# Layer 1's linear map with zero-mean outputs, two deviations from sums of squares, and new queue orders for the last half unit

## Chip, cores and metric

One Trainium2 chip, all 8 of its cores. Each core works on its own 16 of the 128 batches; the cores exchange nothing. The metric is the device time of the slowest core in microseconds.

## What is computed

Two layers of a graph attention over x (128 batches, 128 nodes, H = 384) with an adjacency matrix per batch; then the result is added to x and normalised.

```python
h = x
for l in range(2):
    u_left  = einsum('bih,bjh->bij', h, h @ W_left[l].T) / sqrt(H)
    u_right = einsum('bih,bjh->bij', h, h @ W_right[l].T) / sqrt(H)
    u = u_left on and above the diagonal, u_right below it, masked by adj
    p = exp(u) * adj;  attention = p / (sum(p, axis=2) + 1e-10)
    h_lin = h @ W_lin[l].T + b_lin[l]
    ctx = attention @ h_lin
    h = relu((ctx - mean(ctx)) / (std(ctx, ddof=1) + 1e-3) * ln_a[l] + ln_b[l])
out = layernorm(x + h, eps=1e-5)
```

## The kernel before

A core's 16 batches form 4 quads of 4. A unit is one layer of one quad, so there are 8 units; in order (layer, quad): (0,0) (0,1) (0,2) (1,0) (0,3) (1,1) (1,2) (1,3). The last one, u = 7, is called LAST. It is cut finer than the others, into batches 0 and 1 and then 2 and 3 ("half units"). Every engine has its own queue, written out by hand, and semaphores order them against each other.

Matmuls run in three passes, since each fp32 operand is split into a high and a low part: hi x hi, hi x lo, lo x hi. ScalarE (ACT) makes the high parts by a rounding copy, and VectorE (DVE) or GpSimd (POOL) the low parts by a subtraction.

In a unit PE runs six groups of `sides` (h times W_left and W_right, through a ring of four PSUM banks `ps_r`), `linear` for each batch (the same ring), `scores` (into `ps_u`) and, in the next unit, `context` (the unnormalised p times h_lin, into `ps_c`). A column of ones beside h_lin gives the sum of p. In LAST, `scores` of batches 2 and 3 are followed by `linear(3)`, `context(2)` and `context(3)`, which end PE's queue. There the bias of batch 3's linear map is added by two matmuls with `bias_hi` and `bias_lo` (L553, L554).

Between `scores` and `context` the softmax runs: `select_scores`, `mask_scores` on DVE, `exponentials` on ACT, `attention` on DVE (times adj), `attention_high` on ACT and `attention_low` on DVE (L931, `p_lo`).

The layer's normalisation: `layer_stats` (bn_stats, L943), `layer_moments` (bn_aggr L949, and `eps_s` L954 from the sum of p), `deviation` on POOL (variance to the power 0.5, L1242), `layer_den` (L963), `layer_scale` (reciprocal, L970), `layer_bias` (L977). Then in layer 1 one of two paths: on ACT and POOL (`normalise` L768, `scale_a` L1253, `shift_b` L1258), or on DVE (`scale_a` L999, which subtracts the mean and multiplies by ln_a, and `affine` L1007). `add_residual` (DVE L1021, POOL L1265) applies the relu and adds x; in LAST, for batches 0 and 1, ACT's `relu_out` (L759) goes ahead of POOL's addition. The output's normalisation: `output_stats` (L1029), `output_moments` (L1038), `output_rstd` on POOL (power -0.5, L1248), `output_bias` (L1045), and `output_norm` or `end_norm` (ACT L746, L752; DVE L1051), then a store.

Layer 1's weights are loaded and split at the end of unit 0's `sides` (`weights_high` ACT L692, `weights_low` DVE L874); the raw linear weights (kind 2) lie in the buffer `y[1]`, which unit 1's context overwrites later. In the last half unit, ACT ends batches 0, 1 and 2 and DVE ends batch 3; SP issues all four stores (L476).

Of the kernel before, what the change touches and what calls it, by code (L numbers as in the profile page):

```python
# [25 lines left out]
P = 128  # L26
QB = 4


def gnn_attention_resnorm_kernel(nc, x_nat, x0_t, x_t, adj_pair, w0_flat, w1_side, w_lin_t, rows, cols, out):  # L30
# [21 lines left out]
    DDOF = float(np.sqrt(H / (H - 1.0)))  # L52
# [96 lines left out]
    with ctx:  # L149
# [54 lines left out]
        sd, eps_s, den, k_ln = (pair(n, [P, QB]) for n in ("sd", "eps_s", "den", "k_ln"))  # L204

# [125 lines left out]
        eps_done, den_done, k_done = sem("eps_done"), sem("den_done"), sem("k_done")  # L331
        nb_done, z_done, turned, relu_done = sem("nb_done"), sem("z_done"), sem("turned"), sem("relu_done")
# [16 lines left out]
        END_ORDER = [0, 1, 2, 3]  # L349

        ACT_ENDS, DVE_ENDS = [0, 1, 2], [3]
# [6 lines left out]
        POOL_RES, DVE_RES = [0, 1], [2, 3]  # L358
# [26 lines left out]
        def _(sp):  # L385
# [85 lines left out]
            for b in END_ORDER:  # L471
                if b in ACT_ENDS:
                    sp.wait_ge(act_end_norm_done, ACT_ENDS.index(b) + 1)
                else:
                    sp.wait_ge(dve_end_norm_done, DVE_ENDS.index(b) + 1)
                sp.dma_start(out_q[NQ - 1, :, b, :], y[LAST % 2][:, b, 0:H]).then_inc(out_stored, 16)  # L476
# [4 lines left out]
        def _(pe):  # L481
# [93 lines left out]
            def context(u, b):  # L575
# [16 lines left out]
                else:  # L592
# [4 lines left out]
                    if u == LAST and b >= 2:  # L597
                        pe.wait_ge(lin_lo_last_done, b - 1)
                    else:
                        pe.wait_ge(lin_lo_done, QB * u + b + 1)  # L600
# [59 lines left out]
        def _(act):  # L660
# [29 lines left out]
            def weights_high(l, kind):  # L690
                act.wait_ge(w_loaded[l, kind], 16)
                nc.scalar.activation(w_hi(l, kind), raw_w[kind], ACT.Copy).then_inc(w_hi_done, 1)  # L692
# [19 lines left out]
            def bias_high():  # L712
                act.wait_ge(tab_loaded, 16)
# [41 lines left out]
            def relu_out(b):  # L755

                n = LAST % 2
                act.wait_ge(pool_affine_done, path_count(LAST, b, True))
                nc.scalar.activation(y[n][:, b, 0:H], y[n][:, b, 0:H], ACT.Relu).then_inc(relu_out_done, 1)  # L759

            def normalise(u, b):
                n = u % 2
                if (u, b) == (LAST, 0):
# [5 lines left out]
                                     scale=k_ln[n][:, b:b + 1]).then_inc(act_z_done, 1)  # L769

# [9 lines left out]
            for u in range(LAST):  # L780
                for k in groups(u):
# [18 lines left out]
                if u == 1:  # L800
                    bias_high()
                linear_high(u, 2)
                linear_high(u, 3)

# [46 lines left out]
        @block.vector  # L851
        def _(dve):
# [31 lines left out]

            def linear_sum(u, b):
                if b == 0 and before(u, layer(u)) == 0:
                    dve.wait_ge(tab_loaded if layer(u) else bias0_loaded, 16)
# [7 lines left out]
            def linear_low_last(b):  # L895

                u = LAST
# [47 lines left out]
            def layer_moments(u, i):  # L945
# [4 lines left out]
                last.then_inc(mv_done, 1)  # L950

                part = slice(bs.start, bs.stop)
                sums = context_of(u, bs.start, slice(H, H + 1)) if u == LAST else y[n][:, part, H]
# [3 lines left out]
            def layer_den(u, i):  # L957
# [5 lines left out]
                nc.vector.scalar_tensor_tensor(den[n][:, part], sd[n][:, part], DDOF, eps_s[n][:, part],  # L963
                                               ALU.mult, ALU.add).then_inc(den_done, 1)
# [7 lines left out]
            def layer_bias(u, i):  # L972
# [4 lines left out]
                nc.vector.scalar_tensor_tensor(nb_ln[n][:, part], mv[n][:, part, 0], -1.0, k_ln[n][:, part],  # L977
                                               ALU.mult, ALU.mult).then_inc(nb_done, 1)
# [16 lines left out]
            def scale_a(u, bs):  # L995
                n = u % 2
                for b in bs:
                    dve.wait_ge(mv_done, norm_count(u, norm_part_of(u, b)))
# [11 lines left out]
            def add_residual(u, bs):  # L1010
# [5 lines left out]
                for b in bs:  # L1016
# [4 lines left out]
                    nc.vector.scalar_tensor_tensor(y[n][:, b, 0:H], context_of(u, b, slice(0, H)), 0.0, residual(u)[:, b, :],  # L1021
# [19 lines left out]
            def output_bias(u, i):  # L1041
# [3 lines left out]
                nc.vector.scalar_tensor_tensor(nb_o[n][:, part], mv_o[n][:, part, 0], -1.0, rstd_o[n][:, part],  # L1045
                                               ALU.mult, ALU.mult).then_inc(nb_o_done, 1)
# [25 lines left out]
            for u in range(LAST):  # L1072
                v = u - 1
                for k in groups(u):
# [31 lines left out]
                if u == 0:  # L1106
                    for kind in range(3):
# [16 lines left out]
                if is_unit(v, 1):  # L1124
                    output_stats(v, 2)
                    output_stats(v, 3)
                    output_moments(v, 0)

# [46 lines left out]
            add_residual(v, [3])  # L1175
# [3 lines left out]
            output_stats(v, 3)  # L1179
            output_moments(v, 0)  # L1180
            sides_low(u, 10)
            linear_sum(u, 2)
            sides_low(u, 11)
            linear_low_last(2)
# [5 lines left out]
            output_bias(v, 0)  # L1190
            attention(u, 2)
            output_stats(u, 0)
            attention_low(u, 1)
            attention_low(u, 2)
            output_moments(u, 0)
            linear_low_last(3)
            layer_stats(u, 2)
            output_stats(u, 1)
            layer_moments(u, 2)
            layer_stats(u, 3)  # L1200
            scale_a(u, [2])
            layer_den(u, 2)
            layer_moments(u, 3)
# [177 lines left out]
```

## Time and profile before

| what | us |
|---|---|
| median of the runs shown (219.25 and 219.36) | 219.3 |
| the profiled execution's own time | 219.63 |
| its span on the slowest core | 217.6 |
| spans of the 8 cores | 216.6 to 217.6 |
| busy: PE, DVE, ACT, POOL | 205.1, 163.9, 112.8, 111.2 |

The span goes from a core's first to its last instruction. Times inside it are microseconds from its start. PE is TensorE (its matmuls overlap in the records, so starts matter more than durations), DVE is VectorE, ACT ScalarE, POOL GpSimd, and SP issues DMAs. A row of a timeline has start, duration, engine, line, operation, output<-inputs, shapes and, in brackets, the idle time before it with what ended it.

### The profile page before, as it was taken

What the parts mean: (1) busy time and instruction counts of PE and PEld (TensorE: products, weight loads), DVE (VectorE), ACT (ScalarE), POOL (GpSimd) and SP (SyncE); (2) the same over time, 40 slices, a digit from 0 to 9 for tenths busy, and PEclk for the clock granted to TensorE, in tenths of its full rate; (3) what the DMA queues carried; (4) which work ended last, traced back from release to release, by engine and by line L of the source; (5) the groups of instructions that cost most, each with busy time, mean ns of one, the idle gap of its engine ahead of it and who ended that gap; (6) DMA issues with size and microseconds to landing.
All of it is one profiled execution on the core that took longest, in us unless ns stands there. A gap on an engine that the chain in (4) does not pass through costs nothing.

```text
span 217.6 us, 3325 instructions; the slowest of 8 cores (216.6 to 217.6 us)
## 1 busy us (share of the span) xinstructions
PE 205.1 (94%) x1171; PEld 185.0 (85%) x1171; DVE 163.9 (75%) x359; ACT 112.8 (52%) x208; POOL 111.2 (51%) x117
## 2 busy tenths in 40 slices
PE   7899999999999999999999999999999999999920
PEld 3689987899888998899888998899888999999800
DVE  2539987479643885469689995669779999899994
ACT  3459616431648235530568325970468425853661
POOL 2005967362544513263329965074319916397932
PEclk9999999999999999999999999999999999999975
DMA  5999750300234002340124000550120036120033
GB/s 133 265 311 336 181 201 0 99 2 0 63 82 148 2 12 81 85 115 0 54 65 127 2 0 3 128 161 0 49 81 20 0 93 201 68 80 0 0 145 145
DMA packets 11408, 19.22 MB, mean 88 GB/s; under 512 B 1792, under 2 KB 8960, under 8 KB 11392
## 3 DMA queue, kind: packets, MB, share of 16 engines
q1 hardware_dynamic: 11104, 18.82, 29.2%
q10 hardware_dynamic: 288, 0.20, 0.4%
q8 instruction: 9, 0.15, 0.3%
q14 instruction: 7, 0.06, 0.1%
HBM read 12.72 MB, written 3.15 MB: 73 GB/s over the span
## 4 chain that ended last, share of the span: by engine, by line
PE 85%; DVE 8%; DMA 2%; issue 2%; ACT 1%; POOLq 0%; POOL 0%; ACTq 0%; DVEq 0%
PE ps_r L484 20%; PE ps_r L485 20%; PE ps_r L483 20%; PE ps_u L483 5%; PE ps_u L485 5%; PE ps_u L484 5%; DMA z_t<-w_flat 2%; PE ps_c L589 2%; PE ps_c L591 2%; PE ps_c L590 2%; PE ps_r L530 1%; DVE stat_o L1029 1%; DVE y L1021 1%; PE ps_r L537 1%; PE ps_r L539 1%
## 5 line engine op out<-in xcount | busy, mean ns | idle before, releaser
L882 DVE TENSOR_TENSOR g_lo<-ps_r,g_hi 128x512 fp32r<-128x512 f32 (+1 forms) x52 | 32.0, 624 | 29.5 <-ACT g_hi L700 29.5
L1231 POOL TENSOR_TENSOR lin_lo<-lin,lin_hi 128x384 fp32r<-128x384 f32 x30 | 33.8, 1132 | 37.3 <-ACT lin_hi L710 37.2
L484 PE MATMUL ps_r<-h_lo,ws_hi 128*128 128x512 f32 (+1 forms) x144 | 52.4, 364 | 0.0
L485 PE MATMUL ps_r<-h_hi,ws_lo 128*128 128x512 f32 (+1 forms) x144 | 52.3, 363 | 0.0
L483 PE MATMUL ps_r<-h_hi,ws_hi 128*128 128x512 f32 (+1 forms) x144 | 52.3, 363 | 0.0
L1226 POOL TENSOR_TENSOR h_lo<-h,h_hi 128x512 fp32r<-128x512 f32 x21 | 29.3, 1406 | 23.6 <-ACT h_hi L670 23.6
L700 ACT ACTIVATE g_hi<-ps_r 128x512 fp32r<-128x512 f32 (+1 forms) x52 | 28.0, 545 | 21.4 <-PE ps_r L485 21.0
L484 PE MATMUL ps_r<-wl_lo,h_hi 128*128 128x384 f32 x96 | 32.2, 335 | 0.0
L483 PE MATMUL ps_r<-wl_hi,h_hi 128*128 128x384 f32 x96 | 32.1, 335 | 0.0
L485 PE MATMUL ps_r<-wl_hi,h_lo 128*128 128x384 f32 x96 | 32.1, 335 | 0.0
L710 ACT ACTIVATE lin_hi<-lin 128x384 fp32r<-128x384 f32 x31 | 16.1, 523 | 28.4 <-DVE lin L893 28.3
L485 PEld LDWEIGHTS ps_r<-h_hi,ws_lo 128*128 128x128 f32 x144 | 27.1, 188 | 4.3
L483 PEld LDWEIGHTS ps_r<-h_hi,ws_hi 128*128 128x128 f32 x144 | 27.1, 188 | 3.6
L484 PEld LDWEIGHTS ps_r<-h_lo,ws_hi 128*128 128x128 f32 x144 | 27.1, 188 | 3.5
L483 PE MATMUL ps_u<-g_hi,h_hi 128*128 128x256 f32 x96 | 26.7, 278 | 0.0
L484 PE MATMUL ps_u<-g_lo,h_hi 128*128 128x256 f32 x96 | 26.5, 276 | 0.0
L485 PE MATMUL ps_u<-g_hi,h_lo 128*128 128x256 f32 x96 | 26.5, 276 | 0.0
L1242 POOL TENSOR_TENSOR sd<-mv,exponents 128x2 f32<-128x2 f32 (+2 forms) x14 | 10.8, 768 | 15.3 <-DVE mv L949 15.3
L483 PEld LDWEIGHTS ps_u<-g_hi,h_hi 128*128 128x128 f32 x96 | 18.0, 188 | 0.2
L484 PEld LDWEIGHTS ps_r<-wl_lo,h_hi 128*128 128x128 f32 x96 | 18.0, 188 | 0.1
L483 PEld LDWEIGHTS ps_r<-wl_hi,h_hi 128*128 128x128 f32 x96 | 18.0, 188 | 0.1
L719 ACT ACTIVATE ps_u<-ps_u 128x512 f32<-128x512 f32 (+2 forms) x10 | 4.9, 496 | 25.5 <-DVE ps_u L916 25.5
(112 smaller groups left out, 401.4 us busy)
## 6 DMA issues: line engine op xcount, KB each, us to landing
h<-z_t SPq DMA_DIRECT2D x64, 48.0 KB, 1.9
h<-x_t SPq DMA_DIRECT2D x3, 768.0 KB, 7.2
x_res<-x_nat SPq DMA_DIRECT2D x3, 768.0 KB, 6.1
out<-y SPq DMA_DIRECT2D x2, 768.0 KB, 4.6
y<-w_lin_t SPq DMA_DIRECT2D x2, 576.0 KB, 8.2
masks<-adj_pair SPq DMA_DIRECT2D x4, 256.0 KB, 3.4
adj_nat<-adj_pair SPq DMA_DIRECT2D x4, 256.0 KB, 4.3
h<-x_t SPq DMA_DIRECT2D x3, 256.0 KB, 5.9
```

The source lines that it names most:

```text
L483: pe.matmul(out_ap, a_hi, b_hi, start=first, stop=False)
L484: pe.matmul(out_ap, a_hi, b_lo, start=False, stop=False)
L485: return pe.matmul(out_ap, a_lo, b_hi, start=False, stop=last)
L589: pe.matmul(o, ps[0], lins[0], start=True, stop=False)
L590: pe.matmul(o[:, 0:H], ps[0], lins[1], start=False, stop=False)
L700: nc.scalar.activation(g_hi[:, m, bs.start:bs.stop, side * S:(side + 1) * S], group_bank(u, k, bs), ACT.Copy).then_inc(g_hi_done, 1)
L710: nc.scalar.activation(lin_hi[u % 2][:, b, 0:H], lin_sum(u, b), ACT.Copy).then_inc(lin_hi_done, 1)
L719: nc.scalar.activation(scores_of(u, bs), scores_of(u, bs), ACT.Exp, scale=INV_TEMPER).then_inc(exp_done, 1)
L882: nc.vector.tensor_tensor(g_lo[at], group_bank(u, k, bs), g_hi[at].bitcast(fp32), ALU.subtract).then_inc(g_lo_done, 1)
L1226: nc.gpsimd.tensor_tensor(split_chunk(h_lo, u, c), h32_chunk(u, c), split_chunk(h_hi, u, c).bitcast(fp32), ALU.subtract).then_inc(h_lo_don ...
L1231: nc.gpsimd.tensor_tensor(lin_lo[u % 2][:, b, :], lin32[:, b, :], lin_hi[u % 2][:, b, 0:H].bitcast(fp32), ALU.subtract).then_inc(lin_lo_do ...
L1242: nc.gpsimd.tensor_tensor(sd[n][:, part], mv[n][:, part, 1], exponents[:, 0, part], ALU.pow).then_inc(sd_done, 1)
```

## The change

1. **Zero-mean linear map.** Layer 1's W_lin^T has its mean over the 384 outputs subtracted from each row on the chip, in three steps of bn_stats, bn_aggr and a subtraction on DVE (`centre`), and the bias row is treated in the same way. Then the context of layer 1 has mean zero over its outputs, and the sum of its squares is (H - 1) times the variance. The weights' high and low parts of kind 2 are made in unit 1 rather than in unit 0, and the bias's in unit 2.
2. **Batches 2 and 3 of LAST.** Their bn_stats and bn_aggr go. ACT squares the context and sums the squares in one activation with an accumulator output (`square`), POOL takes the power of that sum, and DVE's `scale_a` is a plain product with ln_a.
3. **One-element forms.** `layer_den`, `layer_bias` and `output_bias` are one tensor_scalar per batch, with the second tensor as a per-partition scalar, in place of one scalar_tensor_tensor for several batches.
4. **Queues of the last half unit.** linear_low(2) goes from DVE to POOL; context(3) runs its last two passes in the other order; batch 2's relu goes to ACT and its residual addition to POOL; batch 2's end norm goes from ACT to DVE, after batch 3's; ACT issues the stores of batches 0 and 1; and DVE's, ACT's and POOL's orders are changed as below.

```diff
+    def squared(u, b):
+        return u == LAST and b >= 2
...
-        END_ORDER = [0, 1, 2, 3]
-        ACT_ENDS, DVE_ENDS = [0, 1, 2], [3]
+        END_ORDER = [0, 1, 3, 2]
+        ACT_ENDS, DVE_ENDS = [0, 1], [3, 2]
...
-        POOL_RES, DVE_RES = [0, 1], [2, 3]
+        POOL_RES, DVE_RES = [0, 1, 2], [3]
...
+                    if (u, b) == (LAST, QB - 1):
+                        pe.wait_ge(p_lo_done, part)
+                        pe.matmul(o, ps[1], lins[0], start=False, stop=False)
+                        pe.wait_ge(lin_lo_last_done, 1)
+                        pe.matmul(o[:, 0:H], ps[0], lins[1], start=False, stop=True).then_inc(ctx_done, 1)
+                        return
...
+            def square(u, b):
+                act.wait_ge(ctx_done, QB * u + b + 1)
+                if b > 2:
+                    act.wait_ge(ss_done, b - 2)
+                nc.scalar.activation(warm[:, 0:H], ctx_bank(b)[:, 0:H], ACT.Square,
+                                     accum_out=ss[:, b:b + 1]).then_inc(ss_done, 1)
...
+                    if u == 1 and k == HC:
+                        weights_high(1, 2)
...
-            relu_out(1)
             attention_high(u, 1)
             attention_high(u, 2)
             linear_high(u, 3)
+            square(u, 2)
+            relu_out(1)
+            square(u, 3)
             output_norm(v, [0])
             output_norm(v, [1])
+            relu_out(2)
             output_norm(v, [2])
             output_norm(v, [3])
-            end_norm(0)
-            end_norm(1)
-            end_norm(2)
+            for b in ACT_ENDS:
+                end_norm(b)
+                act.wait_ge(act_end_norm_done, ACT_ENDS.index(b) + 1)
+                act.dma_start(out_q[NQ - 1, :, b, :], y[LAST % 2][:, b, 0:H]).then_inc(out_stored, 16)
...
+            def centre(c):
+                rows = raw_w[2][:, c, :] if c < HC else b_lin[1]
...
+                nc.vector.bn_stats(centre_stat[:, c, :], rows).then_inc(centre_stats_done, 1)
+                dve.wait_ge(centre_stats_done, c + 1)
+                nc.vector.bn_aggr(centre_mv[:, c, :], centre_stat[:, c, :]).then_inc(centre_mv_done, 1)
+                dve.wait_ge(centre_mv_done, c + 1)
+                nc.vector.tensor_scalar(rows, rows, centre_mv[:, c, 0:1], None, ALU.subtract).then_inc(centred, 1)
...
-                nc.vector.scalar_tensor_tensor(den[n][:, part], sd[n][:, part], DDOF, eps_s[n][:, part],
-                                               ALU.mult, ALU.add).then_inc(den_done, 1)
+                for b in bs:
+                    last = nc.vector.tensor_scalar(den[n][:, b:b + 1], sd[n][:, b:b + 1], ROOT if squared(u, b) else DDOF,
+                                                   eps_s[n][:, b:b + 1], ALU.mult, ALU.add)
+                last.then_inc(den_done, 1)
...
+                    if u == 1 and k < HC:
+                        centre(k)
+                    if u == 1 and k == HC + 1:
+                        weights_low(1, 2)
...
-                    for kind in range(3):
+                    for kind in range(2):
                         weights_low(1, kind)
```

DVE's queue from the last half unit's scores on, after the change, with what stood there before on the right:

```
after                                        before
sides_low(9); add_residual(v,3)              add_residual(v,3) earlier, ahead of layer_scale(u,1)
sides_low(10); linear_sum(2)                 sides_low(9); output_stats(v,3); output_moments(v)
output_stats(v,3); sides_low(11)             sides_low(10); linear_sum(2); sides_low(11)
output_moments(v)                            linear_low_last(2)
select, mask (1), (2); attention(1), (2)     select, mask (1), (2); attention(1); output_bias(v); attention(2)
attention_low(1), (2); output_bias(v)        output_stats(0); attention_low(1), (2); output_moments(0)
linear_low_last(3); output_stats(0)          linear_low_last(3); layer_stats(2); output_stats(1)
eps(2); scale_a(2); output_moments(0)        layer_moments(2); layer_stats(3); scale_a(2); den(2)
den(2); scale(2); eps(3); affine(2)          layer_moments(3); output_moments(1); scale(2); scale_a(3)
scale_a(3); den(3); scale(3); affine(3)      affine(2); output_bias(0); den(3); add_residual(2); scale(3)
output_stats(1); output_moments(1)           output_bias(1); output_stats(2); affine(3)
add_residual(3); output_bias(0)              output_moments(2); add_residual(3); output_bias(2)
output_stats(3); output_bias(1)              output_stats(3); output_moments(3); end_norm(3)
output_moments(3); output_stats(2)
output_moments(2); end_norm(3); end_norm(2)
```

POOL's after: deviation(0), deviation(1), shift_b(v,3), scale_a(0), shift_b(0), scale_a(1), linear_low(2), output_rstd(v), shift_b(1), add_residual(0), deviation(2), add_residual(1), deviation(3), output_rstd(0), add_residual(2), output_rstd(1), output_rstd(3), output_rstd(2). Before, shift_b(v,3) stood ahead of the deviations and linear_low(2) and add_residual(2) were not in it.

## Rows read from the trace of the kernel before

**Rows 1.** The spans of the cores, with the mean granted TensorE clock.
```profile
core 7: 217.6 us, clock 0.981
```

**Rows 2.** The page's chain that ended last, as shares of the span by engine.
```profile
PE 85%; DVE 8%; DMA 2%; issue 2%; ACT 1%; POOLq 0%; POOL 0%; ACTq 0%; DVEq 0%
```

**Rows 3.** Busy time by stage: length, busy (x instructions) of PE, PEld, DVE, ACT, POOL; PEclk, DMA share, GB/s.
```profile
50.00:100.00 50.00, 50.00 (x283) 45.63 (x282) 33.19 (x68) 22.65 (x42) 21.16 (x20) 1.00 0.23 64
```

**Rows 4.** Timeline of PE, units 0 and 1, core 7.
```profile
33.07 0.39 PE L485 MATMUL ps_r<-h_hi,ws_lo 128*128 128x512 f32 x1
33.79 0.41 PE L589 MATMUL ps_c<-lin_hi,p_hi 128*128 128x386 f32 x1 [0.33 <-issue]
...
47.97 0.28 PE L483 MATMUL ps_u<-g_hi,h_hi 128*128 128x256 f32 x1
```

**Rows 5.** Timeline of DVE, units 0 and 1.
```profile
27.41 2.16 DVE L874 TENSOR_TENSOR wl_lo<-y,wl_hi 128x1152 fp32r<-128x1152 f32 x1
...
33.00 0.69 DVE L931 TENSOR_TENSOR p_lo<-ps_u,p_hi 128x512 fp32r<-128x512 f32 x1 [0.21 <-ACT p_hi L728]
...
44.47 0.69 DVE L882 TENSOR_TENSOR g_lo<-ps_r,g_hi 128x512 fp32r<-128x512 f32 x1 [1.35 <-ACT g_hi L700]
```

**Rows 6.** Timeline of PE, end of its queue.
```profile
205.74 0.34 PE L554 MATMUL ps_r<-bias_lo,row_mean 128*128 128x384 f32 x1
...
207.60 0.34 PE L603 MATMUL ps_c<-lin_hi,p_lo 128*128 128x386 f32 x1
```

**Rows 7.** Timeline of DVE from PE's end on.
```profile
206.76 0.51 DVE L899 TENSOR_TENSOR lin_lo<-ps_r,lin_hi 128x384 fp32r<-128x384 f32 x1
...
208.25 0.55 DVE L943 BATCH_NORM_STATS2 stat<-ps_c 128x6 f32<-128x384 f32 x1
208.72 0.60 DVE L999 SCALAR_TENSOR_TENSOR ps_c<-ps_c,mv,row_tab 128x384 f32<-128x384 f32 x1
...
209.54 0.11 DVE L970 RECIPROCAL k_ln<-den 128x1 f32<-128x1 f32 x1
...
210.09 0.61 DVE L1007 SCALAR_TENSOR_TENSOR ps_c<-ps_c,k_ln,row_tab 128x384 f32<-128x384 f32 x1
...
212.59 0.56 DVE L1021 SCALAR_TENSOR_TENSOR y<-ps_c,h 128x384 f32<-128x384 f32 x1
...
214.76 0.48 DVE L1051 TENSOR_SCALAR y<-y,mv_o,rstd_o 128x384 f32<-128x384 f32 x1 [0.66 <-POOL rstd_o L1248]
```

**Rows 8.** Timeline of POOL, and DVE's row that overlaps one of POOL's.
```profile
46.98 1.29 POOL L1226 TENSOR_TENSOR h_lo<-h,h_hi 128x512 fp32r<-128x512 f32 x1
47.05 1.24 DVE L963 SCALAR_TENSOR_TENSOR den<-sd,eps_s 128x4 f32<-128x4 f32 x1 [0.46 <-POOL sd L1242]
...
113.66 1.02 POOL L1253 TENSOR_TENSOR y<-y,row_tab 128x384 f32<-128x384 f32 x1 [2.10 <-ACT y L768]
113.82 0.89 DVE L954 TENSOR_SCALAR eps_s<-y 128x2 f32<-128x2 f32 x1
...
187.22 0.98 POOL L1242 TENSOR_TENSOR sd<-mv,exponents 128x2 f32<-128x2 f32 x1 [3.18 <-DVE mv L949]
...
204.65 1.99 POOL L1265 TENSOR_TENSOR y<-y,h 128x384 f32<-128x384 f32 x2
...
209.55 0.55 POOL L1242 TENSOR_TENSOR sd<-mv,exponents 128x1 f32<-128x1 f32 x1 [0.64 <-DVE mv L949]
```

**Rows 9.** Timeline of ACT, its last high part.
```profile
206.12 0.49 ACT L710 ACTIVATE lin_hi<-ps_r 128x384 fp32r<-128x384 f32 x1
```

**Rows 10.** Groups of ACT's instructions by form: count, busy us, mean ns, idle before.
```profile
L740 ACT ACTIVATE y<-ps_c 128x385 f32<-128x385 f32 x28 | 13.8, 495 | 1.7 <-PE ps_c L591 1.4 <-issue 0.3
L670 ACT ACT_TABLE_LOAD x1 | 1.3, 1283 | 1.7 <-PEq L1374 1.7
```

**Rows 11.** DMA issues by destination: count, KB each, median us to landing.
```profile
out<-y SPq DMA_DIRECT2D x2, 384.0 KB, 2.5
out<-y SPq DMA_DIRECT2D x4, 192.0 KB, 1.9
```

More of the change, by code:

```diff
@@ L976, in layer_bias @@
                 dve.wait_ge(k_done, norm_count(u, i))
-                nc.vector.scalar_tensor_tensor(nb_ln[n][:, part], mv[n][:, part, 0], -1.0, k_ln[n][:, part],
-                                               ALU.mult, ALU.mult).then_inc(nb_done, 1)
+                for b in bs:
+                    last = nc.vector.tensor_scalar(nb_ln[n][:, b:b + 1], mv[n][:, b, 0:1], -1.0, k_ln[n][:, b:b + 1],
+                                                   ALU.mult, ALU.mult)
+                last.then_inc(nb_done, 1)
             def normalise(u, bs):
@@ L1044, in output_bias @@
                 dve.wait_ge(rstd_o_done, out_count(u, i))
-                nc.vector.scalar_tensor_tensor(nb_o[n][:, part], mv_o[n][:, part, 0], -1.0, rstd_o[n][:, part],
-                                               ALU.mult, ALU.mult).then_inc(nb_o_done, 1)
+                for b in bs:
+                    last = nc.vector.tensor_scalar(nb_o[n][:, b:b + 1], mv_o[n][:, b, 0:1], -1.0, rstd_o[n][:, b:b + 1],
+                                                   ALU.mult, ALU.mult)
+                last.then_inc(nb_o_done, 1)
             def end_norm(b):
@@ L1106, in _ @@
                 if u == 0:
-                    for kind in range(3):
+                    for kind in range(2):
                         weights_low(1, kind)
@@ L1127, in _ @@
                     output_moments(v, 0)
+                if u == 1:
+                    centre(HC)
             u, v = LAST, LAST - 1
@@ L1174, in _ @@
             layer_den(u, 1)
-            add_residual(v, [3])
             layer_scale(u, 1)
@@ L1178, in _ @@
             sides_low(u, 9)
-            output_stats(v, 3)
-            output_moments(v, 0)
+            add_residual(v, [3])
             sides_low(u, 10)
             linear_sum(u, 2)
+            output_stats(v, 3)
             sides_low(u, 11)
-            linear_low_last(2)
+            output_moments(v, 0)
             select_scores(u, 1)
@@ L1189, in _ @@
             attention(u, 1)
-            output_bias(v, 0)
             attention(u, 2)
-            output_stats(u, 0)
             attention_low(u, 1)
             attention_low(u, 2)
-            output_moments(u, 0)
-            linear_low_last(3)
-            layer_stats(u, 2)
-            output_stats(u, 1)
[L1199 to L1203, printed above, removed]
+            output_bias(v, 0)
+            linear_low_last()
+            output_stats(u, 0)
+            layer_eps(u, 2)
+            scale_a(u, [2])
+            output_moments(u, 0)
+            layer_den(u, 2)
+            layer_scale(u, 2)
+            layer_eps(u, 3)
+            affine(u, [2])
+            scale_a(u, [3])
+            layer_den(u, 3)
+            layer_scale(u, 3)
+            affine(u, [3])
+            output_stats(u, 1)
             output_moments(u, 1)
-            layer_scale(u, 2)
-            scale_a(u, [3])
-            affine(u, [2])
+            add_residual(u, [3])
             output_bias(u, 0)
-            layer_den(u, 3)
-            add_residual(u, [2])
-            layer_scale(u, 3)
+            output_stats(u, 3)
             output_bias(u, 1)
+            output_moments(u, 3)
             output_stats(u, 2)
-            affine(u, [3])
             output_moments(u, 2)
-            add_residual(u, [3])
-            output_bias(u, 2)
-            output_stats(u, 3)
-            output_moments(u, 3)
             end_norm(3)
+            end_norm(2)
         @block.gpsimd
@@ L1240, in deviation @@
                 part = slice(bs.start, bs.stop)
-                pool.wait_ge(mv_done, norm_count(u, i))
-                nc.gpsimd.tensor_tensor(sd[n][:, part], mv[n][:, part, 1], exponents[:, 0, part], ALU.pow).then_inc(sd_done, 1)
+                if squared(u, bs.start):
+                    pool.wait_ge(ss_done, bs.stop - 2)
+                    power = ss[:, part]
+                else:
+                    pool.wait_ge(mv_done, norm_count(u, i))
+                    power = mv[n][:, part, 1]
+                nc.gpsimd.tensor_tensor(sd[n][:, part], power, exponents[:, 0, part], ALU.pow).then_inc(sd_done, 1)
             def output_rstd(u, i):
@@ L1328, in _ @@
             scale_a(u, 1)
+            linear_low(u, 2)
             output_rstd(v, 0)
@@ L1331, in _ @@
             add_residual(0)
+            deviation(u, 2)
             add_residual(1)
+            deviation(u, 3)
             output_rstd(u, 0)
-            deviation(u, 2)
-            deviation(u, 3)
+            add_residual(2)
             output_rstd(u, 1)
+            output_rstd(u, 3)
             output_rstd(u, 2)
-            output_rstd(u, 3)
 def kernel(**inputs):
```

66 lines of the change are left out of this document (44 added, 22 removed).

## The prediction

> **What bounds the kernel now.** I began with the spans of the cores: they lie within 1 us of each other (the table above), core 7 is the slowest at 217.6 us [rows 1]; everything below is core 7. The chain of work that ended last lies 85% on PE, 8% on DVE [rows 2], and by stages PE is busy 50.00 of 50.00 us [rows 3]. The reader is to see that nothing an engine saves ahead of PE's last matmul can count, unless it closes a hole in PE. So I looked through PE's timeline for holes, then read the other queues from PE's end on.
>
> One hole is early. Between unit 1's sides(1) and context(0,0) PE's starts are 0.72 us apart where 0.23 is the pace, a loss of 0.49 [rows 4]. The row says "issue", but DVE's attention_low(0) ends at 33.00 + 0.69 = 33.69, 0.10 before context starts, and context waits for it; DVE was late because it spent 27.41 to 29.57 on the low part of layer 1's linear weights ahead of select_scores [rows 5].
>
> From PE's last linear the end is a chain: linear(3)'s bias matmul ends at 206.08, context(3) closes at 207.94 [rows 6], then DVE works nearly without a gap to 215.24 [rows 7], and a store ends the span. The last 11.5 us belong to DVE, with POOL's short powers between.
>
> **The change part by part.** Times are on before's clock, core 7. A queued DVE instruction starts some 0.08 before the previous one's recorded end (208.25 + 0.55 against 208.72), a dependent one 0.05 to 0.1 after it [rows 7].
>
> Unit 0: weights_low(1,2) leaves DVE's queue ahead of select_scores. select_scores can start 2.1 us earlier, so attention_low(0) ends before PE needs it and the hole closes: -0.49. Its cover in unit 1: DVE gets three centre steps (bn_stats 0.55, bn_aggr 0.16, a 384-element subtraction that I set at 0.5, together 1.2 each), and weights_low(1,2), 1.4 to 2.5 us; ACT gets weights_high, 1.2. DVE idles 1.35 before a sides_low there, and the last g_lo of the unit starts at 44.47 [rows 5]. Walking the queues: centre(2) ends near 39.5, weights_high 41.1, sides_low(4) 43.0, weights_low 44.4 to 45.6, sides_low(5) at most 46.3. PE wants it at the third chunk of scores(1,0), 47.97 before, 47.5 after the shift [rows 4]. 1.2 us of cover: cost 0. If POOL blocked DVE once more by 1.3, 0.1 would show. centre(3) on DVE behind linear_sum(3) (1.2) delays only sides_low(2,0), whose bank PE wants four groups (about 8 us) later: 0. bias_high and bias_low move one unit later, used in the last unit only: 0.
>
> den, nb_ln and nb_o as tensor_scalars, one per batch: before, den waited behind POOL's h_low (1.24 us) in layer 0's units [rows 8]. PE's pace covers it, before and after, so 0 until the tail; where a one-element form is free of the wait is open (rival 1).
>
> Queues ahead of PE's end: linear_low(2) goes from DVE to POOL (about 1.0 there, done near 204, wanted after 206): 0, since select_scores(1) waits for PE's scores anyway. shift_b(v,3) goes behind two powers on POOL, so add_residual(v,3) stands behind POOL on DVE until about 201.4; sides_low(10) and (11) still come at about 201.4 and 202.7, as before: 0. Behind these, POOL runs output_rstd(v), shift_b(1), add_residual(0) (0.95) until about 206.75.
>
> The tail. ACT's linear_high(3) starts at 206.12 whatever comes before, since PE's linear ends at 206.08 [rows 6, 9]. Without the residual's statistics in front, both attention_lows end at 206.23; linear_low_last(3) runs 206.65 to 207.16 (0.11 earlier), and only one matmul follows it instead of two: context(2) closes near 206.74, context(3) near 207.65, 0.3 earlier.
>
> ACT: square(2) starts 206.85. Copying 385 elements from PSUM takes 0.495 [rows 10]. The write of the accumulator is not in this trace: it costs between 0 (part of the activation) and 0.49 (another whole activation); it writes one element per partition, and the nearest row of that size, a one-element reciprocal on DVE, takes 0.11 [rows 7], so I take 0.15: ss(2) at 207.49. relu_out(1) (0.5) to 207.95, square(3) to ss(3) at 208.60. Without the 0.15 twice the end moves by 0.1 (the rest is DVE's queue), with 0.49 twice by +0.6.
>
> POOL, a power 0.55 [rows 8]: sd(2) 207.55 to 208.10, add_residual(1) to 209.0, sd(3) to 209.52, add_residual(2) to about 211.3.
>
> DVE (starts): output_stats(0) 207.08; eps(2) 207.55; scale_a(2), now a plain product of about 0.55, 207.60; output_moments(0) 208.08; den(2) 208.16; reciprocal 208.35; eps(3) 208.63, waiting for ss(3) with affine(2) queued behind it; affine(2) 208.68; scale_a(3) 209.20; den(3) 209.72; reciprocal 209.87; affine(3) 210.02 to 210.63; output_stats(1) 210.54; moments(1) 211.13; add_residual(3) 211.20; output_bias(0) 211.68; output_stats(3) 211.86; output_bias(1) 212.30; moments(3) 212.46; output_stats(2) 212.56; moments(2) 213.16 to 213.36. Gone against before: two layer_stats (0.47 net each), two bn_aggrs, one add_residual (0.5), one output_bias; added: one end_norm (0.48).
> POOL's rstd(3) ends 213.25, end_norm(3) runs 213.28 to 213.76. rstd(2) would start at 213.43, but DVE's long SBUF instruction holds it, as the power at 187.22, started beside DVE's add_residual, took 0.98 [rows 8]: I let it end 0.4 after that instruction, 214.17. end_norm(2) 214.20 to 214.68, against 215.24: -0.56.
>
> Stores: ACT issues its own two near 212.6 and 213.7, SP the others near 213.8 and 214.7. 384 KB take 2.5 us to land and 192 KB 1.9 [rows 11], so closely issued ones cost each other some 0.6; only the last counts, and most of that is over by its turn: +0.05.
>
> Sum: -0.49 - 0.56 + 0.05 = -1.0 us. The profiled execution took 219.63 us (span 217.6 and 2.0 outside), the median of the runs is 219.3, 0.3 below; I carry the difference over: 218.3 us.
>
> Of tables: only one ACT_TABLE_LOAD of 1.28 us is in the whole run; it serves Copy, Relu, Identity and Exp [rows 10]. A page speaks against this change: the Trainium skill, "ScalarE: Activation LUTs", section "Table sets: the hidden batching unit", lists relu, copy, identity and abs as the cheap functions in every set, and puts a switch of set at about 2.7 us; if Square were outside the loaded set, one switch (2.66 less ACT's idle 0.24) would make an estimated 220.7 us, where the row's own 1.28 makes 219.3. No row here shows Square.
>
> **Rivals.**
> 1. *The one-element tensor_scalars wait behind POOL's streams like the other forms.* For: eps with two elements took 0.89 instead of 0.14 beside POOL's scale_a [rows 8]. Against: no one-element row from SBUF shows it. Price: output_bias(v) at 206.15 waits until 206.75, then den(2) behind add_residual(1) until 209.0: affine(2) starts 209.35 instead of 208.68, +0.67. Time 218.9. By the Trainium skill, "VectorE: DVE Perf Modes", section "Mode 2×_2P", only a single-source instruction whose outermost non-unit dimension splits in two uses both ports; a one-element operand has none, which speaks for my forecast. The two-element row agrees.
> 2. *The early hole stays or opens again in unit 1.* For: core 7's hole is called "issue"; unit 1 gets some 7 us of new work. Against: the 0.10 after attention_low, and 1.2 us of cover. Price: 0.49, and up to 0.5 more as a stall of scores. Time 218.8 to 219.3.
> 3. *Square needs another table (ends slower).* Place: ACT between linear_high(3) and square(2), idle 0.24 there. One load, 1.28 - 0.24 = +1.04, 219.3: just no gain. If that table lacks Relu or Identity there are loads ahead of square(2), relu_out(1) and square(3): 3.84 - 0.24 = +3.6, 221.9 us. It decides from 1.0 us of lateness of ss(3). Against it: four functions share one table.
> 4. *The sums of squares come late (accumulator write near 0.5).* +0.6: 218.9.
>
> **How the numbers follow.** Likeliest 0.57, its own range 217.8 to 218.8 (rows' jitter, the 0.15, the stores). Rival 1 0.18, rival 2 0.10, rival 4 0.07, rival 3 0.08, of which 0.03 beyond 221. Range 217.6 to 219.4: the low end is no accumulator cost and no held rstd(2) (0.4 off); it leaves out most of rival 3 and the corners. 2% (4.4 us), about what a measurement of this kernel can tell from no change, is reached by none but rival 3 with dearer loads: slower 0.02; faster 0.01; within 2% 0.97.
>
> **What would show it.** PE's starts before the first context 0.3 apart or less; no PE wait in scores of unit 1; two Square rows of about 0.5 and their ss; a second ACT_TABLE_LOAD or none; den rows of 0.1 or 0.9; context(3) closing 1.6 after linear(3); the last end_norm 8.6 after it instead of 9.16. Wrong it would be if PE's whole stage got longer, or if POOL's queue set DVE's starts in the tail.

## The result and the profile after

| what | before | after |
|---|---|---|
| median of the runs of the comparison, us | 219.78 (16) | 219.05 (17) |
| ratio, 95% interval | | 0.9957 [0.9943, 0.9971] |
| profiled execution: time; spans of the 8 cores | 219.63; 216.6 to 217.6 | 218.51; 216.1 to 216.8 |
| busy: PE, DVE, ACT, POOL | 205.1, 163.9, 112.8, 111.2 | 205.5, 166.1, 113.5, 113.6 |

The change is worth 0.43%, some 0.9 us, within the 2% that count as no change. The medians differ by 0.7, and on another chip (run e11, below) the cores' spans by 0.6. In most executions of the runs e1, e2, e4 and e9 to e12 some cores, those of the kernel before among them, ran at a mean granted clock of 0.81 to 0.87 instead of some 0.98, so for these runs the mean span of the other cores is compared, with its standard error. The slowest core is core 7 again; its line of the spans:

```profile
core 7: 216.8 us, clock 0.981
```

The first stretch to look at is unit 1, against [rows 4, 5]. PE's timeline of the kernel after (start, duration, engine, line, operation, output<-inputs, shapes, idle time before):

```profile
33.31 0.33 PE L594 MATMUL ps_c<-lin_hi,p_hi 128*128 128x386 f32 x1
```

and DVE's:

```profile
33.00 0.55 DVE L919 BATCH_NORM_STATS2 centre_stat<-y 128x6 f32<-128x384 f32 x1
33.59 0.18 DVE L921 BATCH_NORM_AGGREGATE centre_mv<-centre_stat 128x2 f32<-128x6 f32 x1
33.80 0.55 DVE L923 TENSOR_SCALAR y<-y,centre_mv 128x384 f32<-128x384 f32 x1
...
42.48 1.37 DVE L902 TENSOR_TENSOR wl_lo<-y,wl_hi 128x1152 fp32r<-128x1152 f32 x1
43.91 0.69 DVE L910 TENSOR_TENSOR g_lo<-ps_r,g_hi 128x512 fp32r<-128x512 f32 x1
...
46.49 0.58 DVE L1012 TENSOR_SCALAR den<-sd,eps_s 128x1 f32<-128x1 f32 x4 [0.46 <-POOL sd L1309]
...
56.96 1.15 DVE L923 TENSOR_SCALAR row_tab<-row_tab,centre_mv 128x384 f32<-128x384 f32 x1
```

The first context matmul no longer has idle time before it: its start is 0.23 behind the previous matmul's, the pace, where it was 0.72. The low part of the weights stands in unit 1 at 42.48, and no wait of PE follows. The four one-element `den` instructions take 0.58 together at the place where the one of four elements took 1.24 [rows 8]. The bias's subtraction, 384 elements at 56.96 beside POOL's linear_low from 56.88 to 57.90, took 1.15; it ended 0.21 behind POOL's.

PE's end, against [rows 6]:

```profile
205.03 0.34 PE L559 MATMUL ps_r<-bias_lo,row_mean 128*128 128x384 f32 x1
...
206.54 0.45 PE L606 MATMUL ps_c<-lin_lo,p_hi 128*128 128x384 f32 x1
```

ACT's queue and issues from there on, against [rows 9]:

```profile
205.41 0.49 ACT L721 ACTIVATE lin_hi<-ps_r 128x384 fp32r<-128x384 f32 x1 [0.23 <-PE ps_r L559]
205.93 0.49 ACT L790 ACTIVATE warm<-ps_c 128x384 bf16<-128x384 f32 x1
206.32 0.20 ACT L790 ACTIVATION_READ_ACCUMULATOR warm<-ps_c 128x1 f32 x1
...
207.03 0.49 ACT L790 ACTIVATE warm<-ps_c 128x384 bf16<-128x384 f32 x1
207.41 0.20 ACT L790 ACTIVATION_READ_ACCUMULATOR warm<-ps_c 128x1 f32 x1
...
211.25 0.71 ACT L763 ACTIVATE y<-y,nb_o,rstd_o 128x384 f32<-128x384 f32 x1 [0.88 <-DVE nb_o L1104]
211.99 0.35 ACTq L877 DMA_DIRECT2D out<-y  x1
212.39 0.71 ACT L763 ACTIVATE y<-y,nb_o,rstd_o 128x384 f32<-128x384 f32 x1 [0.43 <-ACT y L763]
213.13 0.35 ACTq L877 DMA_DIRECT2D out<-y  x1
```

and DVE's, against [rows 7]:

```profile
205.93 0.56 DVE L942 TENSOR_TENSOR lin_lo<-ps_r,lin_hi 128x384 fp32r<-128x384 f32 x1
...
206.93 0.56 DVE L1052 TENSOR_TENSOR ps_c<-ps_c,row_tab 128x384 f32<-128x384 f32 x1
207.40 0.18 DVE L1096 BATCH_NORM_AGGREGATE mv_o<-stat_o 128x2 f32<-128x9 f32 x1
207.50 0.17 DVE L1012 TENSOR_SCALAR den<-sd,eps_s 128x1 f32<-128x1 f32 x1
...
207.90 0.63 DVE L1064 SCALAR_TENSOR_TENSOR ps_c<-ps_c,k_ln,row_tab 128x384 f32<-128x384 f32 x1
...
209.33 0.63 DVE L1064 SCALAR_TENSOR_TENSOR ps_c<-ps_c,k_ln,row_tab 128x384 f32<-128x384 f32 x1
...
210.56 0.53 DVE L1079 SCALAR_TENSOR_TENSOR y<-ps_c,h 128x384 f32<-128x384 f32 x1
...
212.59 0.48 DVE L1111 TENSOR_SCALAR y<-y,mv_o,rstd_o 128x384 f32<-128x384 f32 x1
213.25 0.48 DVE L1111 TENSOR_SCALAR y<-y,mv_o,rstd_o 128x384 f32<-128x384 f32 x1 [0.18 <-POOL rstd_o L1315]
```

DVE is as dense as before, with two bn_stats fewer: the last end norm ends at 213.73, which is 8.36 after the bias matmul's end (205.37); before it was 9.16. The stores are the other side of it. POOL's addition beside den(2), its last powers, SP's issues, and the DMA issues by destination (KB each, median us to landing), against [rows 11]:

```profile
207.11 0.87 POOL L1332 TENSOR_TENSOR y<-y,h 128x384 f32<-128x384 f32 x1
...
212.00 1.21 POOL L1315 TENSOR_TENSOR rstd_o<-mv_o,exponents 128x1 f32<-128x1 f32 x2 [0.73 <-DVE mv_o L1096]
...
213.10 1.01 SPq L481 DMA_DIRECT2D out<-y  x2
```

```profile
out<-y ACTq DMA_DIRECT2D x2, 192.0 KB, 2.4
out<-y SPq DMA_DIRECT2D x2, 192.0 KB, 2.5
```

192 KB now need 2.4 and 2.5 us instead of 1.9. In half-microsecond stretches (length, busy PE, PEld, DVE, ACT, POOL, PEclk, DMA share, GB/s) the DMA engines are full for three stretches, from 214.0 to 215.5:

```profile
213.50:214.00 0.50, 0.00 (x0) 0.00 (x0) 0.23 (x1) 0.00 (x0) 0.00 (x0) 0.50 0.11 43
214.00:214.50 0.50, 0.00 (x0) 0.00 (x0) 0.00 (x0) 0.00 (x0) 0.00 (x0) 0.50 0.96 356
214.50:215.00 0.50, 0.00 (x0) 0.00 (x0) 0.00 (x0) 0.00 (x0) 0.00 (x0) 0.50 1.02 375
215.00:215.50 0.50, 0.00 (x0) 0.00 (x0) 0.00 (x0) 0.00 (x0) 0.00 (x0) 0.50 0.97 363
```

**The account.** Where a core's first context matmul starts depends on when its loads came (32.7 to 33.8 over the cores of both profiles), so I count from there. Means over the 8 cores of each profiled execution, in us (the differences are those of the unrounded means); within a kernel the first two columns agree to 0.06 over the cores. "PE's stretch" is the first column, "the tail" the second:

| kernel | first context to last bias matmul's end | from there to DVE's end | DVE's end to span's end | sum |
|---|---|---|---|---|
| before | 172.30 | 9.16 | 2.36 | 183.8 |
| after | 172.04 | 8.36 | 2.91 | 183.3 |
| difference | -0.25 | -0.79 | +0.55 | -0.5 |

The first context's own start is 33.20 before and 33.16 after in the mean. The 0.25 of PE's stretch lie in two places, alike on all cores: some 0.08 between the first two matmuls of the first context product (0.25 apart before, 0.17 after), and some 0.18 ahead of the last unit's last score matmuls. So the profiled executions show a gain of 0.5 us, somewhat less than the runs' times.

### The profile page after: what moved, and what is told of

Read it like the earlier page. It is cut to its first block, busy times and chain, and to the rows that moved or that the text cites. A ratio compares the mean times of both kernels' runs of the same rounds, so it can differ in the third digit from the quotient of the medians.

```text
span 216.8 us, 3368 instructions; the slowest of 8 cores (216.1 to 216.8 us)
## 1 busy us (share of the span) xinstructions
PE 205.5 (95%) x1171; PEld 186.0 (86%) x1171; DVE 166.1 (77%) x396; ACT 113.5 (52%) x212; POOL 113.6 (52%) x119
## 4 chain that ended last, share of the span: by engine, by line
PE 92%; DVE 4%; issue 1%; POOLq 0%; ACT 0%; POOL 0%; DVEq 0%
PE ps_r L489 21%; PE ps_r L488 20%; PE ps_r L490 20%; PE ps_u L488 5%; PE ps_u L490 5%; PE ps_u L489 5%; PE ps_c L504 2%; PE ps_c L596 2%; PE ps_c L594 2%; PE ps_c L595 2%; PE ps_r L535 1%; PE ps_r L544 1%; PE ps_r L542 1%; DVE stat_o L1087 1%; PE ps_u L535 1%
## 5 line engine op out<-in xcount | busy, mean ns | idle before, releaser
L1293 POOL TENSOR_TENSOR lin_lo<-lin,lin_hi 128x384 fp32r<-128x384 f32 x31 | 34.3, 1109 | 34.6 <-ACT lin_hi L721 34.6
L1288 POOL TENSOR_TENSOR h_lo<-h,h_hi 128x512 fp32r<-128x512 f32 x21 | 30.4, 1460 | 26.9 <-ACT h_hi L678 26.9
L936 DVE TENSOR_TENSOR lin<-ps_r,row_tab 128x384 f32<-128x384 f32 x31 | 17.0, 549 | 1.4 <-PE ps_r L490 1.2
```

The costliest lines, as they stand in the source:

```text
L936: nc.vector.tensor_tensor(lin32[:, b, :], lin_bank(u, b), b_lin[layer(u)], ALU.add).then_inc(lin_sum_done, 1)
L1288: nc.gpsimd.tensor_tensor(split_chunk(h_lo, u, c), h32_chunk(u, c), split_chunk(h_hi, u, c).bitcast(fp32), ALU.subtract).then_inc(h_lo_don ...
L1293: nc.gpsimd.tensor_tensor(lin_lo[u % 2][:, b, :], lin32[:, b, :], lin_hi[u % 2][:, b, 0:H].bitcast(fp32), ALU.subtract).then_inc(lin_lo_do ...
```

## The experiments

**The early part alone.** The kernel before with `centre`, and `weights_high(1, 2)` and `weights_low(1, 2)` moved into unit 1, as in part 1 of the change; then the same move without `centre` (the diff shows the main part; `centre(HC)` and the waits for `centred` go too, and the bias's parts are made in unit 1 as before), where nothing is made zero-mean, which this kernel's normalisation doesn't need.

```diff
-                    if u == 1 and k < HC:
-                        centre(k)
                     if u == 1 and k == HC + 1:
                         weights_low(1, 2)
```

> The kernel before with the early part of the change alone: layer 1's linear weights and bias centred, their high and low parts made in unit 1 (weights) and unit 2 (bias); tail untouched. Theory of the hole (PE waited 0.49 us for attention_low, which stood behind the low part of those weights, and all of PE's later work shifts with it): the gap between sides(1) and context(0,0) goes, PE's last bias matmul starts about 0.5 us earlier than in the kernel before's trace, time -0.5 us (ratio 0.998), the tail from there to the last end norm stays at 9.2 us. Rival (the hole was an issue pause of PE, or the new work in unit 1 opens another one): the gap stays or a wait in scores of unit 1 appears, time 0 or more.

> The kernel before with only the move of the splitting of layer 1's linear weights from unit 0 to unit 1, without the centring. Against the run with the centring it prices the four centre steps (about 4.7 us of DVE). Theory (they are covered): the same time as the run with the centring within 0.1 us, -0.5 us against before. Rival (they cost PE something): this one is faster than the run with the centring by over 0.2 us.

> The kernel before with the early part alone (the linear weights and the bias of layer 1 centred, their splitting moved from ahead of unit 1 into it), timed again on another chip in more rounds. Theory (the gap ahead of context(0,0), 0.25 to 0.72 us by core, goes to 0.22, and nothing else changes): faster by 0.1 to 0.5 us, ratio 0.998 to 0.9995. Rival (the prediction's own term, 0.49 us on every core): ratio 0.9975 to 0.998. If the early part only moved the wait: ratio 1.000 or above.

Measured against the kernel before on the same chip: e1 216.76 ± 0.12 against 217.00 ± 0.09; e2 216.82 ± 0.16 against the same; e10, on another chip, 217.03 ± 0.10 against 216.91 ± 0.09. In each, the gap ahead of the first context is 0.23 on all compared cores and PE's stretch is 172.2 (172.3 before), but for one core each of e2 and e10 (173.4 and 173.7, with PE idle for 0.7 ahead of a context near 85 us; why is open). e1 and e2 agree, so `centre` costs nothing that shows: its some 5 us of DVE work lie in cover. What closing the gap gives is -0.24, -0.18 and +0.12, weighted -0.07 ± 0.09: not the 0.5 expected of e1 and e2, less than the 0.1 to 0.5 expected of e10, and not told apart from nothing. Core 7's 0.72 was the largest gap of the profile before (0.72 on three cores, 0.64, 0.53, 0.38, 0.27 and 0.25 on the others); the mean over the pace is 0.31, not 0.49. Nor is the gap there in every execution: in the profile of e4, whose early part is that of the kernel before, it is 0.64 on one of the four compared cores and 0.23, the bare pace, on three.

**The early gap made longer.** The splitting of the linear weights done twice (e9). The same edit without the wait between the two copies (e3) gave no time.

```diff
+                if (l, kind) == (1, 2):
+                    nc.vector.tensor_tensor(w_lo(l, kind), raw_w[kind], w_hi(l, kind).bitcast(fp32),
+                                            ALU.subtract).then_inc(first_copy, 1)
+                    dve.wait_ge(first_copy, 1)
```

> The kernel before, with the splitting of layer 1's linear weights (DVE, 128x1152, 2.16 us in the kernel before) done twice in a row, ahead of the first unit's masking. Theory (this piece of DVE work sets when the first context product can start, and what PE loses there reaches the end): DVE is 1.4 to 2.2 us later at the first unit's p_lo, the gap on PE ahead of context(0,0) grows from 0.72 us on core 7 (0.25 to 0.72 over the cores) to 1.9 to 2.7 us, the span by 1.4 to 2.2 us. Rival (later work has slack that takes up PE's loss, so that the early gap is worth little): the gap grows all the same, but the time by less than 1 us.

Measured: 218.98 ± 0.16 against 216.91 ± 0.09, +2.1. The gap is 1.8 to 2.7 on seven cores (0.9 on one); the first context starts at 34.95 in the mean, 1.75 later. From there to the span's end six cores take 183.7 to 183.8, as before: no later slack takes up what PE loses here. The theory stands for a gap that grows. Two cores take 1.6 more. Their granted clock accounts for it; core 1's timeline and its stretches, and then core 7's:

```profile
35.21 0.63 PE L590 MATMUL ps_c<-lin_hi,p_hi 128*128 128x386 f32 x1 [1.97 <-issue]
```

```profile
30.00:35.00 5.00, 3.23 (x15) 2.32 (x13) 4.04 (x6) 1.59 (x3) 0.13 (x1) 1.00 0.04 18
35.00:40.00 5.00, 4.79 (x16) 4.15 (x17) 2.33 (x5) 2.22 (x5) 4.34 (x5) 0.66 0.00 0
35.50:38.50 3.00, 3.00 (x9) 2.51 (x9) 1.83 (x4) 1.88 (x4) 2.59 (x5) 0.50 0.00 0
...
35.00:40.00 5.00, 4.93 (x23) 4.31 (x24) 3.35 (x6) 2.90 (x6) 4.24 (x5) 1.00 0.00 0
```

After PE had been idle for 1.97 us, the granted clock on core 1 was, within the next 5 us, at the lower of its two levels (0.50, 1.2 GHz; the other is 1.00, 2.4 GHz), as the row from 35.5 to 38.5 shows; over the 5 us it was 0.66 in the mean, and PE issues 16 matmuls where core 7 issues 23. Core 2 has the same 0.66. On the six others, with gaps up to 2.65, it stays at 1.00; what decides between them is open. In this execution the two cores' 1.6 make 0.4 of the mean over the eight, and the later first context makes 1.75.

**The one-element forms alone, and the change without them.** In the kernel before, `den`, `nb_ln` and `nb_o` as in part 3 of the change; and in the changed kernel the old forms:

```diff
-                for b in bs:
-                    last = nc.vector.tensor_scalar(nb_ln[n][:, b:b + 1], mv[n][:, b, 0:1], -1.0, k_ln[n][:, b:b + 1],
-                                                   ALU.mult, ALU.mult)
-                last.then_inc(nb_done, 1)
+                nc.vector.scalar_tensor_tensor(nb_ln[n][:, part], mv[n][:, part, 0], -1.0, k_ln[n][:, part],
+                                               ALU.mult, ALU.mult).then_inc(nb_done, 1)
```

> The kernel before with den, nb_ln and nb_o as one-element tensor_scalars, and nothing else. Theory (a one-element tensor_scalar does not wait for POOL's streams; the old forms did, but mostly under PE's cover): den in layer 0's units falls from 1.24 us to about 0.6 for four, nb_ln(1) in the last unit from 0.90 to 0.2; the time changes by 0 to -0.3 us through PE's two short waits in the last unit (0.16 at 195.06 and 0.08 before the last score chunks). Rival (each costs 0.05 to 0.1 more in the tail, where they wait for nothing): 0 to +0.3 us.

> The changed kernel with den, nb_ln and nb_o as scalar_tensor_tensors again (two tensors in SBUF). Theory (these wait behind POOL's streams, one-element tensor_scalars don't): den in layer 0's units is 1.24 us again; in the tail den(2), at 207.50 beside POOL's add_residual(1) until 207.98, takes about 0.6 instead of 0.17; PE's time from the first context to the last bias matmul is 172.3 us again instead of 172.05; the tail 8.4 to 8.8 us instead of 8.36; time +0.2 to +0.6 us. Rival (the run with the forms alone: they also cost about 0.06 each where nothing is in the way, so they bring nothing in sum): time within 0.1 us.

Alone they give nothing: 217.10 ± 0.08 against 217.00 ± 0.09. But that nothing is a sum. PE's stretch falls to 171.97 (-0.3, of which 0.25 ahead of the last scores), and the tail grows to 9.54 (+0.4), since each one-element form takes some 0.06 longer there, and `nb_o` of four batches 0.57 instead of 0.37 ahead of the last attention_lows.

The changed kernel with the old forms takes 221.09 us in the median (12 runs) against 220.14 before, ratio 1.0035 [1.0013, 1.0057]: the whole change is lost, and more, a loss well above the 0.2 to 0.6 expected. The tail is 8.63 (+0.26), as expected, but PE's stretch is 173.15 instead of the 172.3 expected, +1.1 against the kernel after, on all cores. DVE and POOL in the last unit without the forms:

```profile
199.50 0.74 DVE L1011 SCALAR_TENSOR_TENSOR den<-sd,eps_s 128x1 f32<-128x1 f32 x1
200.28 0.17 DVE L1018 RECIPROCAL k_ln<-den 128x1 f32<-128x1 f32 x1
200.47 0.74 DVE L1025 SCALAR_TENSOR_TENSOR nb_ln<-mv,k_ln 128x1 f32<-128x1 f32 x1
201.14 0.41 DVE L910 TENSOR_TENSOR g_lo<-ps_r,g_hi 128x256 fp32r<-128x256 f32 x1
```

```profile
199.35 0.87 POOL L1319 TENSOR_TENSOR y<-y,row_tab 128x384 f32<-128x384 f32 x1
200.18 1.02 POOL L1314 TENSOR_TENSOR y<-y,row_tab 128x384 f32<-128x384 f32 x1
```

and PE, waiting for the low part that came after them:

```profile
204.35 0.38 PE L488 MATMUL ps_u<-g_hi,h_hi 128*128 128x256 f32 x1 [0.87 <-DVE g_lo L910]
```

The same two instructions with the new forms, in the kernel after, beside POOL's `198.53` stream of 0.87:

```profile
198.78 0.21 DVE L1012 TENSOR_SCALAR den<-sd,eps_s 128x1 f32<-128x1 f32 x1
...
199.22 0.21 DVE L1028 TENSOR_SCALAR nb_ln<-mv,k_ln 128x1 f32<-128x1 f32 x1
```

In the kernel before, one of the two stood beside a POOL stream:

```profile
199.88 1.01 POOL L1253 TENSOR_TENSOR y<-y,row_tab 128x384 f32<-128x384 f32 x1 [0.71 <-ACT y L768]
200.00 0.90 DVE L977 SCALAR_TENSOR_TENSOR nb_ln<-mv,k_ln 128x1 f32<-128x1 f32 x1
```

The old form ends 0.02 behind POOL's stream each time (200.24, 201.22 and 200.90, against 200.22, 201.20 and 200.89): it takes what is left of that stream. 0.74 against 0.21, twice in a row, delays sides_low(9) to (11), and PE's scores have no slack for it. From the second matmul of the first context product to the last score matmul it is 169.84 us in the kernel before, 169.59 with the new forms alone, 170.77 with the new queues alone, 169.66 with both. So the new queue orders need the new forms, and the two parts can't be priced one by one. No run moves shift_b(v,3) alone; that it is this move which puts POOL's streams beside the two instructions is read from the timelines.

**The change without the sums of squares.**

```diff
     def squared(u, b):
-        return u == LAST and b >= 2
+        return False
...
-            square(u, 2)
             relu_out(1)
-            square(u, 3)
...
-            layer_eps(u, 2)
+            layer_stats(u, 2)
+            layer_moments(u, 2)
+            layer_stats(u, 3)
...
```

> The changed kernel with its queues, but batches 2 and 3 get bn_stats and bn_aggr on DVE again instead of the squares on ACT. Theory (DVE's instruction count sets the tail): two bn_stats at 0.47 net and two aggregates at 0.1 more, the stretch from PE's last bias matmul to the last end norm grows from 8.36 to 9.3 to 9.6 us and the time by 0.9 to 1.2 us. Rival (the chain over ACT and POOL already sets the tail, so that DVE has room): it grows by 0.3 us or less.

Measured: 220.3 us (12 runs) against 220.14, ratio 1.0005 [0.9981, 1.0029]. PE's stretch is 172.03, unchanged; the tail is 9.75, +1.39 against the kernel after, a little above the 9.3 to 9.6 expected, and 0.59 longer than before the change. By the ratio the gain is gone; the mean span of a core is 217.80 ± 0.07 against 217.16 ± 0.05 before. So the squares carry more than the whole gain of the change, and the rest of the new order lengthens the tail without them.

**Who issues the stores.** The changed kernel with all four stores of the last unit on SP; then also the last end norm and its store in two halves of 192 columns.

```diff
-            for b in DVE_ENDS:
-                sp.wait_ge(dve_end_norm_done, DVE_ENDS.index(b) + 1)
+            for b in END_ORDER:
+                if b in ACT_ENDS:
+                    sp.wait_ge(act_end_norm_done, ACT_ENDS.index(b) + 1)
+                else:
+                    sp.wait_ge(dve_end_norm_done, DVE_ENDS.index(b) + 1)
                 sp.dma_start(out_q[NQ - 1, :, b, :], y[LAST % 2][:, b, 0:H]).then_inc(out_stored, 16)
...
                 end_norm(b)
-                act.wait_ge(act_end_norm_done, ACT_ENDS.index(b) + 1)
-                act.dma_start(out_q[NQ - 1, :, b, :], y[LAST % 2][:, b, 0:H]).then_inc(out_stored, 16)
```

> The changed kernel, but SP issues all four of the last stores (order of batches 0, 1, 3, 2) and ACT only computes its end norms. In the changed kernel three stores leave within 0.66 us (213.10, 213.13, 213.76), the DMA engines show a share of 0.96 to 1.02 from 214.0 to 215.5, and the last takes about 2.6 us to land instead of 1.9; ACT's own issue of 0.35 us also held end_norm(1) back by 0.43. Theory (the last stores crowd the DMA engines): end_norm(1) and its store come about 0.45 us earlier, the last store lands in about 2.1 us, the stretch from the last end norm to the span's end falls from 3.07 to about 2.6 us, time -0.4 to -0.5 us against the changed kernel. Rival (the landing is long for another reason, such as the distance of the last two, 0.66 us): nothing changes, or SP's issues queue and it is 0.1 later.

> As the run with all stores by SP, and the last batch's end norm and store in two halves of 192 columns each. Theory (the last bytes and not the last issue set the end): the last store carries 96 KB and lands in about 1.8 us, 0.2 to 0.3 us less than there; its end norm ends some 0.07 later; time -0.1 to -0.25 us against that run. Rival (landing is a fixed delay that half the bytes do not shorten): no gain or +0.1 us.

> The changed kernel itself, for a comparison on one chip with the next. By the first comparison: ratio 0.9943 to 0.9971 against the kernel before.

> The changed kernel with all four of the last stores issued by SP, again, beside the changed kernel on one chip. Theory (three 192 KB stores within 0.7 us crowd the DMA engines, and ACT's issues hold its end norm): 0.3 to 0.7 us below the changed kernel, ratio to the kernel before 0.990 to 0.994. Rival (what the first pair showed was a difference between chips): within 0.2 us of the changed kernel.

Measured: e5 218.56 us (11 runs) against 220.14, ratio 0.9927 [0.9903, 0.9952]; DVE's end to the span's end is 2.42 in the mean (2.30 to 2.68), all else as in the kernel after. On one chip, mean spans: e11 216.30 ± 0.08, e12 215.87 ± 0.08, before 216.91 ± 0.09. So SP's issuing is worth 0.4 ± 0.1 us against the changed kernel, and this version beats both. The DMA issues and ACT's end norms on core 1, which now run without a gap (1.31 together; in the kernel after the second started 1.14 behind the first):

```profile
out<-y SPq DMA_DIRECT2D x4, 192.0 KB, 2.0
```

```profile
211.82 1.31 ACT L766 ACTIVATE y<-y,nb_o,rstd_o 128x384 f32<-128x384 f32 x2 [0.89 <-DVE nb_o L1105]
```

On core 7 the four stores leave at 211.99, 212.59, 213.09 and 213.76; in the kernel after at 211.99, 213.13 (ACT), 213.10 and 213.76 (SP). So only the second store leaves earlier, by 0.54, and the last two share the DMA engines with less. Whether ACT's delay of its second store or the two issuing queues weigh more isn't separated. Halving the last store brings nothing further, where 0.1 to 0.25 was expected: 218.66 us, ratio 0.9923 [0.9895, 0.995]; DVE's end comes 0.19 later for the second short instruction (0.07 was expected), and from there to the span's end it is only 0.08 less.

## Why the prediction came out as it did

The time, 219.05, lies in the range (217.6 to 219.4) and within 2%, as foretold, but 0.75 above the predicted 218.3; 0.48 of that is the higher level of the comparison's runs (219.78 for the kernel before, 219.3 at first). Against that level the forecast was -1.0, the result some -0.9 by the ratio and -0.7 by the medians. That agreement is partly luck: against the sum, the hole gave some 0.4 less and the stores took 0.5 more, while PE's last unit gave 0.18 and the tail 0.23 more. These terms add up to a gain of 0.5, as in the account: half of the forecast.

- *"the hole closes: -0.49"*: the mechanism holds (0.72 became 0.23, [rows 4]), the size fails. The term was read from one core. The mean over cores is 0.31, it varies between executions, and timed alone it was -0.07 ± 0.09. That the loss there is real when it grows, e9 shows (+2.1).
- *Cover in unit 1, cost 0*: right. The walk let weights_low end at 44.4 at the earliest on the old clock, 43.9 after the shift; it ended at 43.85, with the last g_lo right behind it and no wait of PE. `centre`'s subtraction took 0.42 to 0.55 (set at 0.5), once 1.15 beside a POOL stream, which cost nothing.
- *"0 until the tail"* for the one-element forms, and *"as before: 0"* for shift_b(v,3) behind the powers: these two failed, and only together do they look harmless. The sum left out waits of PE in the last unit: the forms shortened PE's way to the last scores by 0.18 (alone, in e4, by 0.25). And the new queue orders, the moved shift_b among them, are not free: with the old forms they cost PE 0.93 there (e7 against the kernel before).
- *The tail's walk*: from the bias matmul's end, predicted and measured: context(3) closes 1.57, 1.62; den(2) 2.08, 2.13; affine(2) 2.60, 2.53; affine(3) 3.94, 3.96; add_residual(3) 5.12, 5.19; end_norm(3) 7.20, 7.22. Right to 0.07.
- *"DVE's long SBUF instruction holds"* rstd(2): this step failed. The two last powers take 1.21 together with the 0.12 between them, the second beside end_norm(3) at its full speed (0.55), and the last end norm ends 8.36 after the matmul instead of 8.60. The tail gave -0.79, not -0.56. The row it rested on, 0.98 at 187.22, is a power of two elements, and part of its length is that: in the same trace of the kernel before such a power takes 0.69 with nothing of DVE beside it.

```profile
110.87 0.69 POOL L1242 TENSOR_TENSOR sd<-mv,exponents 128x2 f32<-128x2 f32 x1 [2.53 <-DVE mv L949]
```

- *Stores, "+0.05"*: failed, and the largest miss. From DVE's end to the span's end it took 0.55 more. The sum looked at landing times of single issues and said that the crowd is over by the last one's turn; three of 192 KB issued within some 0.7 us (SP's at 213.10 and 213.76, ACT's at 213.13) keep the DMA engines at 0.96 to 1.02 for 1.5 us, and the last transfer is the one that waits.
- *Rival 1*, that the forms wait behind POOL: no. Beside POOL the rows at 46.49, 198.78 and 199.22 take 0.21 each (the four at 46.49 start 0.12 apart), and den(2), on which the price rested, 0.17 beside the addition from 207.11 to 207.98. The rule of the Trainium skill, "VectorE: DVE Perf Modes", section "Mode 2×_2P", agrees with both sides: the single-source subtraction of 384 elements did wait (1.15), the one-element tensor_scalars didn't.
- *Rival 2*: the hole neither stayed nor opened again. *Rival 3*: Square needs no further table; the run has a single ACT_TABLE_LOAD of 1283 ns, as in [rows 10]. *Rival 4*: the accumulator's read is a row of its own, 196 ns, 0.10 net of overlap (set at 0.15). square(2) started at once behind linear_high(3), 0.56 after the matmul's end instead of 0.77.

## What to carry to other kernels

Price an early stall from all cores, not from the slowest one's profile, and price the last transfers as a group: their issues, their bytes and the engines they share, not each by its landing time. A change of instruction form and a change of queue order that let POOL stream beside DVE belong together, so test each without the other before calling one of them free.

## What the runs showed of the hardware

- A tensor_scalar of one element per partition takes 0.20 us, the scalar_tensor_tensor of one 0.15; beside POOL's streams of 384 elements the first keeps 0.21, the second ends 0.02 behind the stream (0.74, 0.74 and 0.90 in three rows).
- ACT's sum over an activation costs a second row of 196 ns, which overlaps the activation by 0.1.
- POOL's power takes 0.55 with one element per partition, 0.69 with two. The one beside DVE's end norm kept 0.55, where the two-element one took 0.98 beside an add_residual [rows 8]; whether its remaining 0.29 come from the number of elements or from the kind of DVE instruction is open.
- ACT's own issue of a store occupies it for 0.35; with the wait for the end norm before it, ACT stood idle for 0.43 ahead of its next one.
- PE idle for some 2 us was followed by a granted clock of 0.66 in the mean over the next 5 us on two of eight cores (0.50 from 35.5 to 38.5 on core 1), which cost them 1.6 us; on the six others, one of them idle for longer, the clock stayed at 1.00.
